# Small VectorE work moved to GpSimd and ScalarE in a two-layer transformer kernel

**Trace summary.** How to read it: one execution, slowest core, us unless ns; L and a number is a source line. 1 busy time by engine, 2 the same in 40 slices (tenths; PEclk the granted TensorE clock), 3 DMA queues, 4 the chain that set the end, 5 groups by cost and what they waited for, 6 DMA issues and landing times.

```text
span 339.0 us, 9119 instructions; the slowest of 8 cores (336.4 to 339.0 us)
## 1 busy us (share of the span) xinstructions
PE 297.0 (88%) x3436; PEld 150.5 (44%) x3436; DVE 277.6 (82%) x592; ACT 235.7 (70%) x407; POOL 100.7 (30%) x268
## 2 busy tenths in 40 slices
PE   0898888998989988998999998799899989889984
PEld 0684443333434444453444333333436454256643
DVE  7778988898889698788998999998843997988354
ACT  3472377766889687597978851699797878786551
POOL 4501453562772154015031420213140241102021
PEclk9999999999999999799999999999999999999998
DMA  4052737111002000000433022000000000000000
GB/s 125 1 186 60 223 81 136 36 36 42 3 3 64 2 0 3 2 1 3 141 92 54 0 77 65 4 3 2 2 3 0 3 6 4 3 2 2 2 17 16
DMA packets 16050, 12.77 MB, mean 38 GB/s; under 512 B 3304, under 2 KB 15368, under 8 KB 16008
## 3 DMA queue, kind: packets, MB, share of 16 engines
q1 hardware_dynamic: 15720, 11.99, 13.2%
q10 hardware_dynamic: 288, 0.21, 0.4%
HBM read 6.83 MB, written 5.18 MB: 35 GB/s over the span
## 4 chain that ended last, share of the span: by engine, by line
PE 46%; DVE 24%; ACT 13%; issue 9%; DMA 3%; SPq 2%; POOL 1%; POOLq 0%; ACTq 0%; DVEq 0%
DVE l_negp L980 13%; PE ps L1152 10%; ACT l_pT L941 6%; PE ps L1110 6%; PE ps L1133 5%; PE ps L1641 3%; PE ps L1657 3%; PE ps L1188 3%; DVE m_work L1248 2%; DVE m_work L1563 2%; PE ps L1269 2%; PE ps L1259 2%; PE ps L1172 2%; PE ps L1662 2%; DMA Qs<-l_mrows 2%
## 5 line engine op out<-in xcount | busy, mean ns | idle before, releaser
L980 DVE TENSOR_REDUCE l_negp<-ps 128x2 f32<-128x1024 f32 (+3 forms) x144 | 163.9, 1159 | 14.9 <-PE ps L1110 7.0
L941 ACT ACTIVATE l_pT<-ps 128x1024 f32<-128x1024 f32 (+1 forms) x144 | 137.5, 974 | 22.3 <-PE ps L1133 18.7
L1152 PE MATMUL ps<-l_pT,vs 128*9 128x256 f32 (+1 forms) x1408 | 82.7, 334 | 1.4 <-ACT l_pT L941 0.6
L1110 PE MATMUL ps<-Ks,Qs 48*128 48x512 bf16 (+3 forms) x368 | 56.1, 327 | 4.8 <-DVE l_negp L980 1.8
L1133 PE MATMUL ps<-Qs,Ks 51*128 51x256 bf16 (+1 forms) x704 | 53.3, 248 | 4.9 <-DVE l_negp L980 2.4
L1242 POOL TENSOR_TENSOR n_rs<-n_ve,neg_half 128x2 f32<-128x2 f32 (+1 forms) x26 | 18.2, 699 | 94.0 <-DVE n_ve L1236 93.9
L1152 PEld LDWEIGHTS ps<-l_pT,vs 128*9 128x9 f32 x1408 | 26.6, 89 | 28.2 <-issue 19.2
L1133 PEld LDWEIGHTS ps<-Qs,Ks 51*128 51x128 bf16 x704 | 22.5, 94 | 35.3 <-issue 15.0
L915 POOL CAST l_mparts<-l_negm 128x8 bf16<-128x8 f32 (+1 forms) x36 | 6.8, 190 | 104.0 <-DVE l_negm L986 83.5
L1110 PEld LDWEIGHTS ps<-Ks,Qs 48*128 48x128 bf16 x368 | 16.9, 93 | 38.7 <-issue 28.1
L927 POOL TENSOR_SCALAR_AFFINE_SELECT l_pT<-l_pT 128x512 f32<-128x512 f32 x32 | 20.4, 647 | 24.4 <-ACT l_pT L941 24.1
(11 more groups left out here) (157 smaller groups left out, 417.6 us busy)
## 6 DMA issues: line engine op xcount, KB each, us to landing
Ks<-scr_k SPq DMA_DIRECT2D x4, 288.0 KB, 6.0
scr_q<-Ks SPq DMA_DIRECT2D x2, 384.0 KB, 3.1
scr_k<-Ks SPq DMA_DIRECT2D x2, 384.0 KB, 3.2
Ks<-scr_k SPq DMA_DIRECT2D x8, 96.0 KB, 2.6
Qs<-l_mrows SPq DMA_DIRECT2D x48, 3.0 KB
Qs<-scr_q SPq DMA_DIRECT2D x6, 96.0 KB, 2.3
Qs<-scr_q SPq DMA_DIRECT2D x2, 288.0 KB, 5.5
x_tm<-in_x SPq DMA_DIRECT2D x4, 128.0 KB, 4.9
```

Source lines behind the costliest of these rows:

```text
L941: act.activation(dst, src, ACT.Exp, scale=SCALE).then_inc(exped, 1)
L980: dve.tensor_reduce(dst, src, AX_X, ALU.max, negate=True).then_inc(reduced, 1)
L1110: last = pe.matmul(outs[par], Qs[s.layer][r:r + PRODUCT_ROWS, s.g * PAIRS + h2, qs:qs + P], Ks[s.layer][r:r + PRODUCT_ROWS, s.g * PAIRS + ...
L1152: last = pe.matmul(pv_ps[VCOLS * h:VCOLS * h + HD + 1, x.lo:s.nq], vs[s.layer][:, x.kt + i, s.g * GH + h, :], pT[m % PRING][:, h, i * s.nq ...
```

**Timings so far.**

| | before |
|---|---|
| time, median of 3 runs | 340.21 us (339.79 to 340.24) |
| the profiled execution | 341.1 us, span 339.0 us on its slowest core |
| PE busy | 297.0 us (88%) |
| DVE busy | 277.6 us (82%) |
| ACT busy | 235.7 us (70%) |
| POOL busy | 100.7 us (30%) |
| chain that ended last | PE 46%, DVE 24%, ACT 13%, issue 9% |
| DVE: epsilon added, L1236, x26 | 4.1 + 0.6 us |
| DVE: third parts, L1359 and L1605, x16 | 3.1 + 1.7 + 1.2 us |
| DVE: own half, L1593 and L1595, x8 | 1.5 + 1.9 us |
| DVE: placed queries of layer 0, L1028, x4 | 2.8 us |
| DVE: both halves' minimum, L986, x28 | 3.4 + 1.3 us |
| DVE: difference of maxima, L995, x8 | 0.7 + 0.6 us |
| POOL: 256 columns of two float32 tensors, L1462 | 730 ns each |

**Computes.**

```python
# layer 0: causal attention on the normed input, then a recurrence and a gelu FFN
xn = _ln(x, g_attn, b_attn)
q, k, v = split(xn @ qkv_w + qkv_b)
attn = softmax(causal(q @ k.T / sqrt(8))) @ v
attn = attn @ out_w + out_b
x = x + attn
xs, vs = _ln(x, g1, b1), 0
for _ in range(8):
    u = jnp.tanh(attn @ w_ctx + xs @ w_x + b_inl)
    vs = vs + DT * (u - xs - vs)
    xs = xs + DT * vs
x = x + xs
x = x + (gelu(_ln(x, g2, b2) @ ff_w1 + ff_b1) @ ff_w2 + ff_b2)
# after it: x = _layernorm(x0 + x); x = _layernorm(x + x @ weight.T + pooled @ disha)
# layer 1: full attention, then a relu FFN of 512, each with a layernorm of the sum
```

**Patch.** VectorE gives up six small kinds of work. GpSimd adds the epsilons itself ahead of its root, takes the third bf16 parts of q and k in both layers, blends the core's own half (three operations in place of two), and takes the difference of maxima. In the sequences of layer 0 with at most 512 keys, VectorE writes its maxima where GpSimd reads them, without a minimum of two halves between. ScalarE copies the placed queries of layer 0. TensorE issues eleven products of 512 columns ahead of its first turn. The masks' halves and the ones of layer 0 wait in the scheduler for the last scale of the first stage, and the ones of layer 1 are set in four pieces. The constants of the scheduler change too, so that the order on all engines is made anew.

```diff
+FIRST_WARM = 11
+ONES_PARTS = 4
 def pool_us(cols):
-    return 0.2 + 0.0021 * cols
+    return 0.19 + 0.0021 * cols
 def stats_us(nt):
-    return 0.3 + 0.40 * nt
-ROOT_US = 0.74
+    return 0.12 + 0.40 * nt
+ROOT_US = 0.98
...
-WINDOW_US, WARM_LEVEL, WARM_LEAST, WARM_SPARE, WARM_MOST = 3.41, 4456, 2398, 0.264, 6
+WINDOW_US, WARM_LEVEL, WARM_LEAST, WARM_SPARE, WARM_MOST = 3.41, 5002, 1534, 0.227, 6
...
     def set_needs(self, name):
-        if name == "halves":
-            return [(("first", "scale", len(FIRST_CHUNKS) - 1), 0)]
+        if name in ("halves", "ones0"):
+            return [(("first", "scale", len(FIRST_CHUNKS) - 1), 1)]
...
     def gpsimd(pool, entry):
-            pool.wait_ge(joined, q + 1)
+            if q not in join_no:
+                pool.wait_ge(reduced, u.max_last[q] + 1)
+            else:
+                pool.wait_ge(joined, join_no[q])
+            if q in u.after:
+                pool.tensor_tensor(lower[:, after_no[q], 0:nt], flat, negm[:, u.after[q], 0:nt, :], ALU.subtract)\
+                    .then_inc(lowered, 1)
...
     def scalar(act, entry):
+            if layer == 0:
+                place_queries(lambda to, of: act.activation(to, of, ACT.Copy), entry)
...
     def stats(self, dve, b, src):
         last.then_inc(self.norms.mean_var, 1)
-        dve.wait_ge(self.norms.mean_var, no)
-        dve.tensor_scalar(self.ve[:, b, 0:nt], self.mv[:, b, 0:nt, 1], EPS, None, ALU.add)\
-            .then_inc(self.norms.eps_added, 1)
 
     def root(self, pool, b):
-        pool.wait_ge(self.norms.eps_added, self.norms.stats_no[self.which, b])
-        pool.tensor_tensor(self.rs[:, b, 0:nt], self.ve[:, b, 0:nt], self.norms.neg_half[:, 0:nt], ALU.pow)\
+        pool.wait_ge(self.norms.mean_var, self.norms.stats_no[self.which, b])
+        pool.tensor_scalar(self.rs[:, b, 0:nt], self.mv[:, b, 0:nt, 1], EPS, None, ALU.add).then_inc(self.norms.eps_added, 1)
+        pool.wait_ge(self.norms.eps_added, self.norms.root_no[self.which, b])
+        pool.tensor_tensor(self.rs[:, b, 0:nt], self.rs[:, b, 0:nt], self.norms.neg_half[:, 0:nt], ALU.pow)\
             .then_inc(self.norms.rooted, 1)
...
+def split_third(pool, third, rest, second, done, seen):
+    pool.wait_ge(*seen)
+    pool.tensor_tensor(third, rest, second, ALU.subtract).then_inc(done, 1)
...
+        elif name == "own_q":
+            pool.wait_ge(y2T_ready, b + 1)
+            mine, other = by_share(yT[b])
+            pool.tensor_scalar(tiles_of(own_half[b]), mine, S(0), None, ALU.mult).then_inc(own_yT_ready, 1)
+            pool.tensor_scalar(tiles_of(own_yT[b]), other, S(1), None, ALU.mult).then_inc(own_yT_ready, 1)
+            pool.wait_ge(own_yT_ready, 3 * b + 2)
+            pool.tensor_tensor(own_yT[b], own_yT[b], own_half[b], ALU.add).then_inc(own_yT_ready, 1)
...
     def _(pe):
                 pe.wait_ge(id_ready, 1)
+                for _ in range(FIRST_WARM):
+                    pe.matmul(ps[:, SIDE_BANK * BANK:(SIDE_BANK + 1) * BANK], ident_bf[:, :],
+                              ident_bf[:, :].unsqueeze(1).to_broadcast([P, BANK // P, P]), start=True, stop=True)
                 for entry in program.order["pe"]:
```

More of the change, by code:

```diff
@@ L132, in rows_from, with scale_on_pool @@
     return found
+def scale_on_pool(which, b):
+    return which in SCALES_ON_POOL and b in SCALED_CHUNKS
 def relu_on_dve(b, j):
@@ L151, in __init__ @@
                      + [Seq(1, g, *of) for of in RANGES[1] for g in range(NG)])
+        of = [(s.layer, s.q0, s.nq, s.k0) for s in self.seqs]
+        self.range_of = [sorted(set(of)).index(x) for x in of]
         self.of_layer = [[q for q, s in enumerate(self.seqs) if s.layer == layer] for layer in range(2)]
@@ L167, in __init__ @@
         self.late = [q for q in self.of_layer[1] if q not in self.early]
+        self.joins = [q for q, s in enumerate(self.seqs) if s.k1 - s.k0 > BANK or q in self.after]
         self.max_first = {}
@@ L212 @@
 HOLDS = {HOLD_FROM: HOLD_TO}
+SCALES_ON_POOL = ()
+SCALED_CHUNKS = (0, 1, 2)
+FIRST_WARM = 11
+ONES_PARTS = 4
 ENGINES = ("pe", "act", "dve", "pool", "sp")
@@ L248 @@
 DMA_MB_US = 0.205
+NO_BONUS = (0,) * 9
 BONUS = {
[L251 to L255, removed]
+    ("max", "pe"): 0.202, ("key", "pe"): 0.096, ("weigh", "pe"): -0.056, ("out", "pe"): 0.359,
+    ("turn", "pe"): 0.302, ("turn", "act"): 0.438, ("turn", "sp"): 1.584, ("weigh", "act"): 0.135,
+    ("out", "dve"): 0.315, "mid": (0.348, 0.196, 0.352, 0.439), "last": (0.039, 0.497, 0.613), "first": 1.143,
+    "set": -1.766, ("of", "max"): (-0.005, 0, 0, 0, 0.003, 0, 0.014, 0, 0),
+    ("of", "key"): (0, 0, 0, 0, 0, 0, 0, 0, 0.078)}
+AHEAD = 0.18
 IN_SLOTS = ("max", "key", "place", "turn_max", "turn_out")
 IN_WEIGH_BANK = ("weigh",)
-WINDOW_US, WARM_LEVEL, WARM_LEAST, WARM_SPARE, WARM_MOST = 3.41, 4456, 2398, 0.264, 6
+WINDOW_US, WARM_LEVEL, WARM_LEAST, WARM_SPARE, WARM_MOST = 3.41, 5002, 1534, 0.227, 6
 class Program:
@@ L308, in make_streams @@
         streams["set"] = ([("set", "halves"), ("set", "ones0")] + [("set", "wx", k) for k in range(1, ITERS)] + [
-            ("set", "lin"), ("set", "ones1"), ("set", "blank"), ("set", "picks0"), ("set", "picks1")])
+            ("set", "lin")] + [("set", "ones1", n) for n in range(ONES_PARTS)] + [("set", "blank"), ("set", "picks0"), ("set", "picks1")])
         for layer in range(2):
@@ L354, in jobs_of @@
         if kind == "set":
-            return [("pool", {"halves": 2.0, "ones0": 1.8, "wx": 0.56, "lin": 0.95, "ones1": 2.8, "blank": 1.6,
+            return [("pool", {"halves": 2.0, "ones0": 1.8, "wx": 0.56, "lin": 0.95, "ones1": 2.6 / ONES_PARTS + 0.1, "blank": 1.6,
                               "picks0": 2.2, "picks1": 2.2}[entry[1]], None)]
@@ L358, in jobs_of @@
             cols = (PAIRS * 2 * P, PAIRS * 2 * P // (entry[1] + 1))
-            return [("pe", PARTS * sum(cols) / 2400 + 0.02, "full"), ("act", act_us(cols[0], 1), None),
-                    ("dve", dve_us(cols[1]), None)]
+            placed = [("pe", PARTS * sum(cols) / 2400 + 0.02, "full")]
+            if entry[1] == 0:
+                return placed + [("act", act_us(cols[0], 1) + act_us(cols[1]) - OVERLAP["act"], None)]
+            return placed + [("act", act_us(cols[0], 1), None), ("dve", dve_us(cols[1]), None)]
         if kind == "first":
@@ L451, in needs @@
             q = entry[1]
-            if n == 0:
-                return [(("max", u.max_last[q]), 1)]
-            return [(("turn_max", q - 2), 0)] if q >= 2 else []
+            found = [(("max", u.max_last[q]), 1)]
+            if n == len(self.jobs[entry]) - 1:
+                found += [(("turn_max", q - 2), 0)] if q >= 2 else []
+            elif q in u.after:
+                found += [(("split", u.after[q]), 0)]
+            return found
         if kind == "turn_max":
@@ L526, in chunk_needs @@
         u = self.u
-        found = [((kind, name, b - 1), n)] if b and isinstance(name, str) else []
+        found = [((kind, name, b - 1), min(n, len(self.jobs[kind, name, b - 1]) - 1))] if b and isinstance(name, str) else []
         def after(step, job=None):
@@ L657, in bonus @@
         if isinstance(stream, str):
-            return BONUS.get((stream, engine), 0.0)
+            q = entry[1]
+            if stream in ("max", "key", "weigh"):
+                q = {"max": u.max_unit, "key": u.key_unit, "weigh": u.step}[entry[0]][q] if entry[0] in (
+                    "max", "key", "weigh") else q
+                q = q if isinstance(q, int) else u.step[q[0]].q if entry[0] == "key" else q.q
+            return BONUS.get((stream, engine), 0.0) + BONUS.get(("of", stream), NO_BONUS)[u.range_of[q]]
         if stream[0] in ("mid", "last"):
@@ L717, in release @@
         kind = entry[0]
-        if self.takes_slot(kind) and n == (2 if kind == "place" else 1):
+        if self.takes_slot(kind) and n == (len(self.jobs[entry]) - 1 if kind == "place" else 1):
             self.slot_free[self.slot[entry]] = max(self.ends[entry][1:])
@@ L845, in attention @@
     rc = sb("rc", [P, CT, GH])
+    join_no = {q: n + 1 for n, q in enumerate(u.joins)}
     early_tiles = u.seqs[u.early[0]].nq // P
@@ L928, in gpsimd, with place_queries @@
                                pattern=[[0, GH], [1, P]], channel_multiplier=-1).then_inc(masked, 1)
+    def place_queries(copy, entry):
+        _, layer, c, g = entry
+        _, (q0, q1) = chunk_columns(layer, c)
+        copy(Qs[layer][:, g * PAIRS:(g + 1) * PAIRS, q0:q1],
+             slot(entry)[:, 1, 0:PAIRS * (q1 - q0)].rearrange("p (h t) -> p h t", h=PAIRS)).then_inc(queries_set[layer], 1)
     def scalar(act, entry):
@@ L977, in vector @@
             src = slot(entry)[:, :, 0:len(x.pairs) * x.w].rearrange("p two (h k) -> p two h k", h=len(x.pairs))
-            dst = negp[:, x.q, x.t, x.part, :].rearrange("p (h two) -> p two h", two=2)[
+            dst = (negp[:, x.q, x.t, x.part, :] if x.q in join_no else negm[:, x.q, x.t, :]).rearrange("p (h two) -> p two h", two=2)[
```

(64 more changed lines are left out.)

36 lines of the change are left out of this document (15 added, 21 removed).

**Predicted.** The prediction took VectorE and TensorE to bound the kernel in turn. Its terms, 4 us for the lighter VectorE, 1 us for the eleven products and 1 us for the later ones, summed to 6 us: 334.2 us, range 329.5 to 338.5 us.

**After the run.** New time over old: 0.9713, so faster.

The changed kernel took 330.13 us as the median (329.42 to 331.84), against 340.21 us before; the ratio is 0.9713, with a 95% interval of 0.9685 to 0.9741. The ratio compares means and stands for 9.8 us less (the medians lie 10.1 us apart), where 6 were forecast; the time lies inside the forecast range. On cores whose mean granted clock was 1.000, the span went from 336.8 and 337.2 us to between 325.9 and 327.6 us. These are two lines each of the views by core, before first and after second.

What follows compares the result with a forecast made beforehand.

Steps and rivals of the forecast that it cites:

- VectorE's lighter load: Whole kernel: VectorE loses 19.5 of 277.6 us, its 24% of the chain shrinks by 7%, 5.7 us, of which 4 counted.
- the eleven products: At the start: eleven products before TensorE's first turn make four idle products needless, 1 us or a little more.
- the ones set later: At the start: the third chunk's scale no longer runs beside a GpSimd memset, sparing TensorE a 1.1 us wait; 1 us counted.
- The strongest rival: Chunk-to-scores path: slower GpSimd pieces and GpSimd load slowing VectorE in SBUF give back 8 us, 342 us; slower given 0.09.

**Why the prediction was right, and where it was not.**

The prediction said 334.2 us (329.5 to 338.5) and "faster", from three terms: 4 us from VectorE's lighter load, 1 us from the eleven products, and 1 us from the ones set later. The kernel took 330.13 us against 340.21 us. Direction and range held, the range by 0.6 us; the sum was 4 us short. One step was wrong in kind and one cause was left out, so that the range held is in part luck.

**The main cause.** The gain comes from a new order of the work on all engines together with a lighter VectorE. By ratios to the kernel before (0.9713 for the change): the eleven products and the later ones alone gave 0.9969, so 1.1 us. The new order and these edits of the start, with the six kinds of work put back on VectorE, gave 0.9859, so the order adds 3.7 us ((0.9969 - 0.9859) x 340.2). Moving the work in that order gives the last 5.0 us ((0.9859 - 0.9713) x 340.2). The intervals of these runs are up to 2 us to each side, and the start was not taken out of the new order, so the three terms are rough. The cores with clock 1.000 bear them out, with medians over all executions of 337.1 us before, 335.8 us with the start's edits, 331.5 us in the new order with the work on VectorE, and 326.5 us for the change: steps of 1.3, 4.3 and 5.0 us. That order and moves both count is not in doubt.

**The lighter load: near in size, wrong in how it works.** The prediction took 24% of the chain as VectorE's part, let it shrink with VectorE's work by 7%, and took 4 of the 5.7 us. In the new order the moves were worth 5.0 us, and VectorE's part of the chain did fall, from some 81 us to some 75 us (23% of 327.7 us). But the step said that the time falls with that part, in whatever order. With the same moves made in the old order, VectorE's busy time fell from 277.6 to 259.0 us and its part of the chain to some 75 us as well (22% of 340.1 us), and nothing was won: the kernel took 341.9 us, ratio 1.0045, and 337.1 us on cores with clock 1.000, the same as before. What VectorE gave up went into waits, ahead of its maxima for TensorE's scores (13.4 us before, 22.2 us in that kernel, 13.5 us in the changed one) and ahead of its scales for GpSimd's roots (2.0, 6.4 and 2.9 us), and GpSimd came to 7% of the chain from 1%. The load counts only where the lists of the other engines use the room: running 12.7 us of throwaway work on VectorE in the new order raised the time to 336.6 us. So that 4 us came near the 5.0 us is partly luck.

**What was left out: the order made anew.** The diff changes the scheduler's durations and preferences, and the prediction gave that no term. It is worth 3.7 us with the work left on VectorE, and it decides whether the moves pay: old preferences and idle products with the moved work took 349.5 us, and the new ones with the old work 347.9 us. What the good order does is visible at the recurrence, the long stage in the middle. Its first product begins at about 84 us before and with the moves alone, at 77 to 80 us in the new order with the work on VectorE, and at about 75 us with the work moved. More exp work then runs from 200 to 225 us, where the recurrence of the last chunk stands: 3.7 us before, 7.4 us and 11.9 us.

**The eleven products and the later ones: 2 us forecast, 1.1 us measured.** The prediction had the eleven make four idle products of 1.9 us needless, for 1 us or a little more. The four did not go away: with the start's edits alone all four stayed, and in the changed kernel two stayed (0.84 us), since their number comes from the scheduler's account of TensorE's activity, in which the eleven do not appear. But behind the eleven they took 1.03 us in place of 1.91 us on a core whose input came at the same time, and the first real product began 0.66 us sooner. That term was about right in size, by a shorter time of the four in place of their absence. The 1 us for the later ones was wrong: the edit orders the plan and places no wait, and the memset began at 11.97 us on that core in both kernels. It met the fourth chunk's scale (2.08 us) in place of the third's (2.42 us), since the work ahead had become shorter. In the changed kernel the collision is gone (0.59 us), because GpSimd has third parts to do ahead of the memset. The moves in the old order show that this is enough: without the later ones the memset began at 16.38 us, behind two third parts, and the scales took 0.77 and 0.59 us.

**The other side.** The strongest rival was that GpSimd's slower operations stand in the path from each chunk to its scores, and that its use of the SBUF slows VectorE, up to 342 us. The moves in the old order came to that time (341.9 us), but only in part that way: TensorE waited 1.8 us for the own half blended on GpSimd, VectorE 9.0 us for roots ahead of all its scales against 3.1 us before, and the long wait was for scores. A third part of 256 columns took 670 ns on GpSimd in layer 0 and 711 ns in layer 1, against 421 and 416 ns on VectorE. The Trainium skill, in "GPSIMD Engine Reference", section "Engine selection", calls GpSimd about two times slower for operations with two inputs; this case shows 1.6 to 1.7 times. In the changed kernel little of it was waited for: TensorE waited 0.2 us for blended halves, and VectorE 4.1 us for roots.

Still open: which of the six moves matters most, whether the start's edits are worth the same 1.1 us in the new order, and whether another place for the moved pieces in GpSimd's list would have made them pay in the old order.

**What to carry to other kernels.**

When every engine works a fixed list, taking work off a busy engine can give nothing until the lists of the others are made anew for it; in this kernel the same moves were worth 5.0 us in one order and nothing in another. The weights of this scheduler fitted the work they came with: after moving work, fit again, and judge moves and weights only together, for each alone, with the order made anew, cost about 2% here. To tell load from order, freeze the order and edit only what the lists carry: move the work in the old order, move it back in the new one, and load the engine with throwaway work; these three runs agreed on what the page could not show. Compare cores whose input came at the same time before reading the start of a trace: here the slowest core of one run hid what the eleven products did.

**What the runs showed of the hardware.**

A scale of 128x128 float32 from SBUF to SBUF on VectorE takes 340 ns as a rule, but far longer when it meets a GpSimd memset. The changed kernel still has such a place, with the ones of layer 1, although they are set there in pieces of 0.73 us. These are its timeline rows of GpSimd, then of VectorE:

```profile
86.55 1.41 POOL L1961 MEMSET Ks<- 128x768 f32 x2
87.90 0.73 POOL L2004 MEMSET picks_q<- 128x768 f32 x1
88.58 0.88 POOL L2004 MEMSET picks_k<- 128x768 f32 x1
```

```profile
86.64 2.15 DVE L1289 TENSOR_SCALAR m_work<-attn_tm,n_mv,n_rs 128x128 f32<-128x128 f32 x2
```

The two operations took 1887 and 2083 ns and ended at 88.79 us. They had begun with the first memset of the row and lasted through the next two, so cutting the ones in pieces did not free VectorE while memset follows memset. The Trainium skill, in "GPSIMD Engine Reference", section "Key points", states that GpSimd shares its SBUF interfaces with VectorE and contends with VectorE's instructions in a two-port mode or with two SBUF inputs; the 2.43 us of two such scales before, the 2.48 us with the start's edits alone and the 2.15 us here agree with it as far as the two engines hold each other up. In which mode the scales ran, no trace here shows. The scale that reads PSUM (L1289 into `x_tm`) took 402 to 410 ns in all its eight executions, and no run here put a long memset beside it.
